# Square norms of a mixer's projections as quadratic forms with half a matrix, summed on VectorE

### Which function is being tuned?

```python
q = (einsum('bsd,dhk->bshk', inputs, Wq) + bq) * scale      # 8 heads of 256; scale = 256 ** -0.25
k = (einsum('bsd,dhk->bshk', inputs, Wk) + bk) * scale
def _phi(x, proj):
    u  = einsum('bshd,md->bshm', x, proj)
    sq = 0.5 * sum(square(x), axis=-1, keepdims=True)
    return exp(u - sq) * (1.0 / sqrt(256)) + 1e-6
phi_q, phi_k = _phi(q, proj), _phi(k, proj)
kv   = einsum('bshm,bshk->bhmk', phi_k, v)
attn = einsum('bshm,bhmk->bshk', phi_q, kv) / z[..., None]  # z: phi_q with the sum of phi_k
```

### What was edited?

The sum of squares of W^T x is x^T (W W^T) x. A setup now makes W W^T per head (`squares`), of which the block right of the diagonal (rows 0 to 127, columns 128 to 255) is not made and the block left of it is taken double (`QF`). Its high and low parts stand in WH and WL in the place of W. `form` multiplies x with it; the matmuls of block k = 0 have 256 columns instead of 512. VectorE multiplies the 255 columns of each head in bank 0 with the rows of XN, in place, with the sum as accumulated output; column 255 is the linear part. ScalarE's two squares and its multiply by -1 go. As the queries phase of the last pair now reads XN too, XN is reloaded behind its tiles, in five pieces.

```diff
 # sync, the last pair of block B
-sp.wait_ge(fin_v, 1 + 3 * g + 1)
-for to, from_ in split_rows(XN[:, :, 0:D], ft_dram.rearrange("(t r) d -> r t d", r=R)):
-    sp.dma_start(to, from_).then_inc(early_in, 16)
...
+for k in range(0, T, 5):
+    sp.wait_ge(pj_used, done((2 * g + 1) * T + k + 4))
+    for to, from_ in split_rows(XN[:, k:k + 5, 0:D], ft_dram[k * R:(k + 5) * R, :].rearrange("(t r) d -> r t d", r=R)):
+        sp.dma_start(to, from_).then_inc(early_in, 16)

 # TensorE, setup: squares("k") behind features("k"), squares("q") behind turn("v")
+def squares(k):
+    for o in range(DT):
+        for h in range(2):
+            for c_ in range(2):
+                last = pe.matmul(bank[6 + o][:, h * D:h * D + (o + 1) * P], WTs[k][:, 2 * h + c_, o * P:(o + 1) * P],
+                                 WTs[k][:, 2 * h + c_, 0:(o + 1) * P], start=(c_ == 0), stop=(c_ == 1))
+    last.then_inc(set_pe, 1)

 # TensorE, a tile
-products(bank[0], par, B, WH, WL).then_inc(pj_full, 1)
+form(bank[0], par, B, WH, WL).then_inc(pj_full, 1)
+halves = lambda ap: ap.rearrange("p (h b c) -> p h b c", h=2, b=2)
+def form(to, par, B, high, low):
+    for n, (x_, w_, k) in enumerate(((xtm, high, 1), (xtm, high, 0), (xtm, low, 1), (xtm, low, 0), (xtl, high, 0), (xtl, high, 1))):
+        if n == 4:
+            pe.wait_ge(xtl_full, done(B))
+        if k:
+            last = pe.matmul(to[0:R, :], one_pass(x_[:, par, k, :]), one_pass(w_[:, k, :]), start=(n == 0), stop=(n == 5), skip_group_check=True)
+        else:
+            pe.matmul(halves(to[0:R, :])[:, :, 0, :], one_pass(x_[:, par, k, :]), one_pass(halves(w_[:, k, :])[:, :, 0, :]),
+                      start=False, stop=False, skip_group_check=True)
+    return last

 # ScalarE, setup: WH and S1 come from the squares' banks
-act.activation(one_pass(WH[:]), WS["k"][:], ACT.Copy).then_inc(w_hi, 1)
+QF = {(0, 0): SCALE ** 2 / 2, (1, 0): SCALE ** 2, (1, 1): SCALE ** 2 / 2}
+def forms(to, as_):
+    for o, b_ in ((0, 0), (1, 0), (1, 1)):
+        last = act.activation(as_(halves(to[:, o, :])[:, :, b_, :]), halves(bank[6 + o][:])[:, :, b_, :], ACT.Copy, scale=QF[o, b_])
+    return last
+act.wait_ge(set_pe, SPE * g + 4)
+forms(WH, one_pass).then_inc(w_hi, 1)
...
+act.wait_ge(set_pe, SPE * g + 7)
+forms(S1, lambda ap: ap).then_inc(set_a, 1)

 # ScalarE, a tile
-act.wait_ge(pj_full, done(B))
 act.wait_ge(e_used, done(B - (1 if zero(t) else 2)))
-for h in range(2):
-    last = act.activation(EB[:, par, h * D:(h + 1) * D], bank[0][0:R, h * D:(h + 1) * D], ACT.Square, scale=SCALE * 0.5 ** 0.5,
-                          accum_out=sq[:, par, h:h + 1])
-last.then_inc(pj_used, 1)
-act.wait_ge(pj_used, done(B))
-act.mul(nsq[:, par, :], sq[:, par, :], -1.0).then_inc(nsq_full, 1)
...
-act.wait_ge(nsq_full, done(B))
+act.wait_ge(pj_used, done(B))
 act.wait_ge(u2_full, done(B))

 # VectorE, setup
-v.tensor_tensor(one_pass(WL[:]), WS["k"][:], WH[:], ALU.subtract).then_inc(k_split, 1)
+for o, b_ in ((0, 0), (1, 0), (1, 1)):
+    last = v.scalar_tensor_tensor(out=one_pass(halves(WL[:, o, :])[:, :, b_, :]), in0=halves(bank[6 + o][:])[:, :, b_, :], scalar=QF[o, b_],
+                                  in1=halves(WH[:, o, :])[:, :, b_, :], op0=ALU.mult, op1=ALU.subtract)

 # VectorE, a tile: behind PTL (block A, queries), ahead of the graph layer's work
+if not last_(t):
+    v.wait_ge(pj_full, done(B))
+    for h in range(2):
+        form = bank[0][0:R, h * D:(h + 1) * D - 1]
+        last = v.scalar_tensor_tensor(out=form, in0=form, scalar=1.0, in1=row(XN, t)[:, 0:D - 1], op0=ALU.mult, op1=ALU.mult,
+                                      accum_out=sq[:, par, h:h + 1])
+    last.then_inc(nsq_full, 1)
+    v.wait_ge(nsq_full, done(B))
+    v.scalar_tensor_tensor(out=nsq[:, par, :], in0=sq[:, par, :], scalar=-1.0, in1=bank[0][0:R, D - 1::D], op0=ALU.mult, op1=ALU.subtract).then_inc(pj_used, 1)

 # VectorE, block A, keys: EBL moves ahead of XH and XL
+v.tensor_tensor(one_pass(EBL[:, par, :]), EB[:, par, :], EBH[:, par, :], ALU.subtract)
 v.tensor_copy(one_pass(XH[:, par, 0:D + 1]), row(XN, t)).then_inc(xh_full, 1)
 v.wait_ge(xh_full, B - g * T + 1)
-v.tensor_tensor(one_pass(XL[:, par, 0:D + 1]), row(XN, t), XH[:, par, 0:D + 1], ALU.subtract)
-v.tensor_tensor(one_pass(EBL[:, par, :]), EB[:, par, :], EBH[:, par, :], ALU.subtract).then_inc(el_full, 1)
+v.tensor_tensor(one_pass(XL[:, par, 0:D + 1]), row(XN, t), XH[:, par, 0:D + 1], ALU.subtract).then_inc(el_full, 1)
```

More of the change, by code:

```diff
@@ L648, in build @@
         g_in = [sem("g_in0"), sem("g_in1")]; o_full = sem("o_full"); o_used = sem("o_used")
-        w_hi = sem("w_hi"); k_split = sem("k_split"); w_split = sem("w_split"); xtl_full = sem("xtl_full")
+        w_hi = sem("w_hi"); w_split = sem("w_split"); xtl_full = sem("xtl_full")
         HB = T + 1
@@ L762, in mixer_block @@
                 last_ = lambda t: isinstance(t, int) and t == T
-                SV, SA, SPE = 6, 2, 7
+                SV, SA, SPE = 7, 3, 9
+                QF = {(0, 0): SCALE ** 2 / 2, (1, 0): SCALE ** 2, (1, 1): SCALE ** 2 / 2}
+                halves = lambda ap: ap.rearrange("p (h b c) -> p h b c", h=2, b=2)
                 @block.sync
@@ L793, in _ @@
                         sp.wait_ge(set_pe, SPE * g + 1)
-                        sp.wait_ge(k_split, g + 1)
                         sp.dma_start(WS["v"][:], head_cols(Wv, g)).then_inc(wv_in, 16)
@@ L820, in _ @@
                         sp.wait_ge(z_out, 16 * (XE * SLOT // P))
-                        sp.wait_ge(early_in, 112)
+                        sp.wait_ge(early_in, 112 + 128)
                 @block.gpsimd
@@ L884, in setup, with features @@
                         turn("q", 2, set_v, SV * g + 2)
-                        for i_, (k, s_, n) in enumerate((("k", set_v, SV * g + 3), ("q", set_a, SA * g + 1))):
-                            pe.wait_ge(s_, n)
+                        def features(k, to):
                             for o in range(DT):
@@ L890, in setup @@
                                     for c_ in range(2):
-                                        last = pe.matmul(bank[2 * i_ + o][:, h * D:(h + 1) * D], WTs[k][:, 2 * h + c_, o * P:(o + 1) * P],
+                                        last = pe.matmul(bank[to + o][:, h * D:(h + 1) * D], WTs[k][:, 2 * h + c_, o * P:(o + 1) * P],
                                                          projT[:, c_, :], start=(c_ == 0), stop=(c_ == 1))
                             last.then_inc(set_pe, 1)
+                        def squares(k):
[5 more added lines that the diff above has]
+                            last.then_inc(set_pe, 1)
+                        pe.wait_ge(set_v, SV * g + 3)
+                        features("k", 0)
+                        squares("k")
+                        pe.wait_ge(set_a, SA * g + 1)
+                        features("q", 2)
                         turn("v", 4, wv_in, 16 * (g + 1))
+                        pe.wait_ge(w_hi, 4 * g + 2)
+                        pe.wait_ge(set_v, SV * g + 5)
+                        squares("q")
                         pe.wait_ge(wp_in, 16 * (g + 1))
@@ L902, in setup @@
                         last.then_inc(set_pe, 1)
-                        pe.wait_ge(set_v, SV * g + 5)
+                        pe.wait_ge(set_v, SV * g + 6)
                         pe.wait_ge(set_a, SA * g + 2)
@@ L911, in setup @@
                         last.then_inc(set_pe, 1)
-                        pe.wait_ge(set_v, SV * g + 6)
+                        pe.wait_ge(set_v, SV * g + 7)
+                        pe.wait_ge(set_a, SA * g + 3)
                     def finish_keys(g):
@@ L1030, in _ @@
                             act.sem_inc(s_, 2)
+                    def forms(to, as_):
+                        for o, b_ in ((0, 0), (1, 0), (1, 1)):
+                            last = act.activation(as_(halves(to[:, o, :])[:, :, b_, :]), halves(bank[6 + o][:])[:, :, b_, :], ACT.Copy, scale=QF[o, b_])
+                        return last
                     def setup(g):
                         act.wait_ge(u2_full, done(2 * g * T - 1))
-                        act.wait_ge(set_v, SV * g + 1)
-                        act.activation(one_pass(WH[:]), WS["k"][:], ACT.Copy).then_inc(w_hi, 1)
                         act.wait_ge(set_pe, SPE * g + 2)
@@ L1043, in setup @@
                         last.then_inc(w_hi, 1)
-                        act.wait_ge(set_pe, SPE * g + 5)
+                        act.wait_ge(set_pe, SPE * g + 4)
+                        forms(WH, one_pass).then_inc(w_hi, 1)
+                        act.wait_ge(set_pe, SPE * g + 6)
                         for o in range(DT):
@@ L1048, in setup @@
                         act.wait_ge(set_pe, SPE * g + 7)
+                        forms(S1, lambda ap: ap).then_inc(set_a, 1)
+                        act.wait_ge(set_pe, SPE * g + 9)
                     def queries(g):
                         act.wait_ge(u2_full, done((2 * g + 1) * T - 1))
-                        act.wait_ge(set_a, SA * g + 2)
```

(13 more changed lines are left out.)

### What does the profiler show before the change?

The page is one execution under the profiler, slowest core; times in us unless marked ns, Lnnn a source line. Parts: engine busy times, 40 slices in busy tenths (PEclk is TensorE's granted clock), DMA queues, the critical chain, the costliest instruction groups (busy, mean ns, idle before and its releaser), DMA issues. The chain is left out here.

```text
span 2080.8 us, 35038 instructions
## 1 busy us (share of the span) xinstructions
PE 1704.9 (82%) x8845; PEld 1381.7 (66%) x8846; DVE 1240.7 (60%) x3199; ACT 882.3 (42%) x2451; POOL 951.2 (46%) x1061
## 2 busy tenths in 40 slices
PE   1803997998997997799999989998999682529996
PEld 0603785886776877688777777886777561528885
DVE  4685353554444557566667765666777764736775
ACT  1420563663664661333233423332333476515552
POOL 0205777777777600466645645775555000331212
PEclk9956998998998998799999999999999795559998
DMA  3073112111111101122232245226222530374420
GB/s 82 10 163 91 24 29 59 26 27 23 31 29 22 26 22 41 46 83 83 81 101 71 75 129 160 82 83 148 71 71 71 109 78 25 91 195 136 143 85 23
DMA packets 150898, 153.26 MB, mean 74 GB/s; under 512 B 72421, under 2 KB 124066, under 8 KB 150838
## 3 DMA queue, kind: packets, MB, share of 16 engines
q1 hardware_dynamic: 107396, 84.00, 15.5%
q0 software_dynamic: 41760, 67.94, 13.5%
q10 hardware_dynamic: 1684, 0.65, 0.1%
HBM read 123.35 MB, written 32.44 MB: 75 GB/s over the span
## 5 line engine op out<-in xcount | busy, mean ns | idle before, releaser
L838 POOL DMA_INDIRECT GACC<-sj_dram,idxT x416 | 412.6, 992 | 135.5 <-issue 135.5
L1200 DVE TENSOR_TENSOR GACC<-bank,GACC 125x265 f32 x416 | 180.0, 433 | 220.7 <-PE bank L942 147.1
L849 POOL DMA_INDIRECT G1B<-ft_dram,sidxB x208 | 213.0, 1024 | 88.4 <-issue 47.5
L849 POOL DMA_INDIRECT G0B<-ft_dram,sidxB x208 | 206.9, 995 | 94.1 <-issue 53.2
L942 PE MATMUL bank<-RSB,PD 128*125 128x265 f32 x832 | 234.6, 400 | 12.5 <-DVE GACC L1200 12.4
L942 PEld LDWEIGHTS bank<-RSB,PD 128*125 128x125 f32 x832 | 149.3, 189 | 71.1 <-DVE GACC L1200 43.9
L1080 ACT ACTIVATE WqTB<-bank 125x256 f32<-125x256 f32 x200 | 74.8, 379 | 237.7 <-PE bank L950 237.7
L1080 ACT ACTIVATE WqTA<-bank 125x256 f32<-125x256 f32 x200 | 74.9, 380 | 138.4 <-PE bank L950 136.1
L1214 DVE TENSOR_REDUCE GACC<-bank 128x96 f32 (+1 forms) x104 | 26.8, 257 | 167.0 <-PE bank L935 167.0
L1090 ACT ACTIVATE WqTB<-bank,nsqB 125x256 f32<-125x256 f32 x200 | 83.8, 470 | 92.6 <-PE bank L950 92.6
L1967 POOL DMA_INDIRECT out_dram<-O,ids x32 | 34.4, 1074 | 187.5 <-DVEq L2127 180.2
(11 more groups left out here) (536 smaller groups left out, 4821.8 us busy)
## 6 DMA issues: line engine op xcount, KB each, us to landing
RBA<-rel_dram SPq DMA_DIRECT2D x104, 125.0 KB
buf_dram<-ZB SPq DMA_DIRECT2D x32, 257.0 KB, 8.2
W1e<-in_L_ffn_w_dram SPq DMA_DIRECT2D x8, 1024.0 KB, 7.1
W2e<-in_L_ffn_w_dram SPq DMA_DIRECT2D x8, 1024.0 KB, 10.8
GACC<-sj_dram,idxT POOLq DMA_INDIRECT x416
BR<-buf_dram POOLq DMA_DIRECT2D x8, 516.0 KB, 7.0
BE<-buf_dram SPq DMA_DIRECT2D x8, 512.0 KB, 4.4
G0B<-ft_dram,sidxB POOLq DMA_INDIRECT x208
```

What stands on the lines that cost most here:

```text
L838: pool.indirect_dma_start(out=SJ[:, u, :], out_offset=None, in_=sj_dram, in_offset=bass.IndirectOffsetOnAxis(ap=idxT[:, u:u + 1], axis=0)) ...
L849: pool.indirect_dma_start(out=G[par][:, k, :], out_offset=None, in_=ft_dram, in_offset=bass.IndirectOffsetOnAxis(ap=sidx[:, par, k:k + 1], ...
L1200: v.tensor_tensor(acc, bank[6 + k % 2][0:R, 0:265], acc, ALU.add).then_inc(o_used, 1)
```

### How fast was the old version?

| | |
|---|---|
| median time | 2081.81 us |
| the profiled execution: its time, its span | 2082.39 us, 2080.8 us |
| TensorE matmul busy | 1704.9 us, 82% |
| VectorE busy | 1240.7 us, 60% |
| ScalarE busy | 882.3 us, 42% |
| GpSimd busy | 951.2 us, 46% |
| mean granted TensorE clock | 0.903 |

### What happened to the run time?

New time over old: 1.0667, so slower.

The changed kernel takes 2222.03 us (median of 4 runs, 2216.01 to 2225.5) against 2080.43 us, a ratio of 1.0667 with a 95% interval of 1.0643 to 1.0691: 142 us slower. The forecast was 2106 us, range 2076 to 2134. The profiled execution took 2225.5 us, its span is 2223.9 us, the mean granted clock 0.906 against 0.903.

A forecast was written before the change was run, and what follows sets the result against it. The prediction took the mixer loops as near TensorE's limit, with VectorE's ordered list also binding. Costs of 22 + 12 + 3 + 3 less a gain of 10 gave at most +30 us; missed slack made it 2106 us, range 2076 to 2134.

The forecast's parts named there:

- VectorE idles 1.29 us; the new work fills all of it: Block B's queries phase: new VectorE work takes up the 1.29 us idle per tile, so the period stays about 6.9 us.
- in the keys phase it idles 2.04 us: Block B's keys phase: despite this VectorE idle time, sums wait for the first product; tiles estimated 6.45 us against 6.3.
- The new VectorE work costs 1.3 to 1.4 us per tile: Every tile: two multiply-and-sum instructions of 0.48 us each and a small dependent one on VectorE, 1.3 to 1.4 us.
- Three half-width matmuls save 0.12 us each, in 200 tiles 70 us: First product of each tile: three of six matmuls cut from 512 to 256 columns, saving 70 us of TensorE work.
- Block A's queries phase gains nothing, +3 us: Block A's queries phase: sums behind the low part of P delay the exponential and next transposes, eating the saving; about +3 us.
- The squares put 22 us on the setups: Four setups: two square products each, 2.8 us per square by estimate, straight onto the path as TensorE is busy; 22 us.
- The slack that was missed: Whole kernel: some unidentified slack should take a few us off the summed loss of at most +30 us.
- The late reload of XN costs 3 us: Behind the last tiles: the reload of XN, now placed there, adds about 3 us.
- The strongest way to the other side, 2034 us: All tiles: VectorE's idle time takes its new work, TensorE's 70 us return less the setups' 22; faster by over 0.3%: 0.16.

### Why was the prediction wrong?

The direction was right and the size was not: 2106 us forecast, which is 24 us above the 2081.81 us known then, and 2222.03 us measured, 142 us slower. The main cause of the measured outcome is a load of four tile numbers into VectorE's registers, once per tile of block B: 1.7 us of work in VectorE's sequencer, the part that reads the instructions and does the register work, bounds checks included. It used to run while TensorE worked on the products; the change put 1.1 us of VectorE work and a wait for TensorE ahead of it, so that it stands exposed between the sums of squares and the additions of the edges' sums, and TensorE waits for those (its idle time there rose from 12.5 to 132.6 us). The changed kernel without the loads takes 2036 us instead of 2222, the old kernel without them 2054 instead of 2084: the loads cost 30 us before the change and 186 us after it. The old kernel with the load made twice takes 2212 us instead of 2084; the changed kernel with nothing but the load's place in the order changed (between the two multiplies of the sums and the small instruction behind them) takes 2136 us.

Point by point:

- *"In block B's queries phase VectorE idles 1.29 us; the new work fills all of it", and in the keys phase it idles 2.04 us.* This is the step that failed. In the queries phase the idle time was the load itself: in the tile that was read it began at 1200.7 us and ended at 1202.1, and the addition of the edges' sums came at 1202.37. The profile put this idle time down to TensorE, but it infers that from the semaphore event that came last, and TensorE's product had ended at 1201.76. In the keys phase the wait for TensorE was real (the old kernel without the loads kept its keys tiles at 6.3 us), but the load already ran inside that wait, and new work ahead of the load pushed it out behind. The new work filled nothing; it pushed the load back. The keys tiles were forecast to go from 6.3 to 6.45 us and took 7.88 and 7.90; the queries tiles were to stay at 6.9 us, which was read from one tile (their mean was 7.12 and 7.28), and took 8.53 and 8.34. Block B was forecast to lose 12 us (the forecast's own tiles, 50 keys tiles of 0.15 us each, give only 7.5) and its tiles lost 137.
- *The new VectorE work costs 1.3 to 1.4 us per tile.* It takes 1.06 us: two multiplies with accumulation of 0.42 and 0.46 us that start 0.34 us apart, two reads of the accumulator of 0.14 us that run almost wholly beside them, and the small instruction that ends it. With the loads left out of both kernels VectorE had room for it: block B's tiles then got shorter by the change, 5.99 against 6.31 us (keys) and 6.55 against 6.74 us (queries).
- *Three half-width matmuls save 0.12 us each, in 200 tiles 70 us.* The spacing is right, 0.12 against 0.23 us to the next matmul. In block A's keys phase the whole 0.36 to 0.39 us per tile came back.
- *Block A's queries phase gains nothing, +3 us.* It gained 0.12 to 0.14 us per tile, 6 us in all. The chain was the forecast one, low part of P, norms, exponential, but it did not get longer: the exponential was to start about 1.4 us after the low part of P ended; it starts 1.00 us after it, and did so after 0.94 to 1.04 us before the change. A's keys phases gained 13.6 us where 10 were forecast.
- *The squares put 22 us on the setups.* Right: 2.8 us each with TensorE busy around them. The stretches that hold the four setups grew by 5.9, 5.0, 3.5 and 5.6 us, 20 us in all.
- *The slack that was missed takes a few us off the sum of +30.* The forecast read this from no row, and no run shows such a slack; the one large term that the sum lacked was a cost, the load.
- *The late reload of XN costs 3 us.* It cost nothing that the trace shows: the next block begins 0.3 us after VectorE's last addition. From the last tile's subtraction to the next block's first instruction the time grew by 1.5 us only (19.6 to 21.1); the other 6.7 of the 8.2 us behind the last tile lie in later stages of the kernel that the change does not touch, and why is left open.
- *The strongest way to the other side, 2034 us, if VectorE's idle time takes its new work.* The changed kernel without the loads took 2036 us. The agreement is chance: the loads' old cost of 30 us is out of that number too. Against the old kernel without the loads (2054 us) the change gains 18.5 us and not the 48 of this way, so even with the loads gone less than the 70 us of TensorE's time came back: three narrow matmuls save some 0.35 us per tile, and the tiles of block A's queries phases got 0.12 to 0.14 us shorter, those of block B in three of its four phases 0.20 to 0.31 us.

### What carries over to other kernels?

An engine's idle time is room for new work only if its sequencer is idle as well: before filling a gap, look at the register loads, checks and address arithmetic of the engine's queue in that gap, above all where the end of the idle time is put down to "issue" in some tiles (before the change 37.5 of the 220.7 us ahead of the additions were). Where a tile loads indices into registers, place the load behind instructions that run long and wait for nothing (here four multiplies of 1.43 us hid all but 0.22 us of it), not behind a wait and ahead of what another engine waits for. And when work is added to an in-order engine, follow what stands behind it in program order, sequencer work included: here moving the load ahead of one small instruction was worth 86 us.

### What did the runs show of the hardware?

- Loading four values from SBUF into VectorE's registers takes 0.34 us for the load, then four times a group of register operations (0.18 to 0.19 us) and an assertion (0.02 us) that follow about 0.27 us apart; with the address arithmetic the next VectorE instruction that needs them comes 1.7 us after the load began. The Trainium skill, Runtime: NRT & Kernel Launch, section Instruction fetch mechanics, puts the register loads of a program's preamble at about 200 ns per register; in this kernel one load of four registers took 0.343 us, and the register operations and checks behind it took longer than the load.
- The sequencer ran ahead of VectorE through four multiplies without a wait between them: a load that stands behind them in program order began at 1120.1 us, before the first of them started (1120.19), and all but 0.22 us of it passed under them.
- A multiply of 125 x 255 in place in PSUM with a sum as second output took 0.45 us on VectorE, and the read of the accumulator 0.14 us, of which nearly all is hidden by the multiplies; before the change ScalarE needed 0.38 and 0.20 us for the square of 125 x 256 and its accumulator. The Trainium skill, VectorE: DVE Perf Modes, section Two Vector instructions with no wait between them, says that an instruction which also writes out its accumulator is two, the main one and the read; the trace shows both.
- The granted clock does not explain the difference: over 860 to 1745 us of the span, block B and a little behind it, it was 0.96 before and 0.98 after, and TensorE was busy 807 us of it before and 728 us after.
